# A two-layer decoder on eight cores: three pieces of the delta attention stage stand in another order on TensorE, VectorE and ScalarE

## The chip, the cores and the metric

One Trainium2 chip, eight cores, each with its own TensorE (matrix products), VectorE, ScalarE, GpSimd and SyncE (which issues the DMAs here). All eight cores run the same program. The time is the device time of the slowest core in microseconds.

## The reference, cut to what matters

The model is a post-norm decoder of two layers on `x` of 4 x 512 x 512 float32, with `ctx` of the same shape. Each of its six blocks is added to its input and layer-normed. The change concerns the fourth block only, a gated delta rule with 16 heads of 128:

```python
mixed = hidden_states @ W_qkv                       # q, k, v of 16 heads x 128
mixed = silu(conv(mixed, 4 taps, causal, per channel))
q, k, v = split(mixed)
q = l2norm(q) * DK ** -0.5;  k = l2norm(k)
beta = sigmoid(hidden_states @ W_b)
g = -exp(A_log) * softplus(hidden_states @ W_a + dt_bias)
def step(S, inp):                                   # over the 512 tokens
    S = S * exp(g_t)
    delta = (v_t - k_t @ S) * b_t
    S = S + outer(k_t, delta)
    o_t = q_t @ S
o = o * silu(hidden_states @ W_z)
o = o * rsqrt(mean(o * o) + eps) * norm_weight
return o @ W_out
```

## The kernel before

`delta_attention` holds this block. The recurrence is computed in chunks of 128 tokens, `C` = 4 chunks to a sequence. There are 16 heads and 4 sequences; an iteration of the main loop takes one head and `S` = 2 of the sequences ("pairs" 0 and 1, the index `s`), so there are `PAIRS` = 32 of them, two to a head: the even one takes sequences 0 and 1, the odd one 2 and 3. Three things run interleaved, at different depths of the pipeline, with names that the loop gives them:

- `a` = it: projection, convolution and turning of k and v. `products(s, which, steps)` issues the matmuls of `project` (K0 is k of pair 0, V1 is v of pair 1; four steps each, one per 128 input channels, into one PSUM bank per pair). On ScalarE `tap` takes the first tap out of the bank, on VectorE `conv_taps` adds three, ScalarE's `tanh` and VectorE's `silu` follow. `turn_k`, `gram` and `turn_v` on TensorE transpose k, build the Gram matrix and transpose v; `turned_v` on ScalarE writes `v_tok`. `scaled_gram` on VectorE (its last instruction is L1945, which writes `n_t`, shown as `x_tok`) gives the matrix to invert.
- `n` = it - 3: the triangular inverse. Blocks of 32 x 32 on the diagonal are solved by GpSimd, once for a head, that is for two iterations. They go there by DMA through HBM: `grams_of`, `blocks_of`, GpSimd's `solve`, `inverses_of`, `inverse_of` on SyncE. `turned_inverse` (L1957) waits on VectorE for them, and then levels 5 and 6 double the blocks with `off_left` and `off_both` on TensorE, `double5`, `decayed_left` and `double6` on VectorE.
- `r` = it - 4: the scan over the four chunks, in the order `weigh` (TensorE), `weighted` (ScalarE), `grow` (TensorE), `carry` (VectorE), `recall` (TensorE), `remain` (VectorE), and the next `weigh`.

Every engine works through its own list in order; the list is written by hand in the loop bodies, one loop per engine, and steps wait for each other by semaphores. An instruction that waits holds up all behind it on its engine. The queries and the gate `z` of a head are made in its even and its odd iteration (`own_queries`, `own_gates`).

For what follows: before the change the head of an iteration is, on TensorE, half of K0, `weigh` of chunk 0, the other half of K0, `grow`, half of K1, `turn_v` of the previous iteration's pair 1 and `recall`. The first `weigh` waits for `u_decay`, the last product of `double6` of the previous iteration. `tanh` of V1 belongs to the previous iteration as well.

## Time and profile before

| | |
|---|---|
| three timed runs | 2206.44, 2359.51, 2362.31 us, median 2359.51 |
| the profiled execution | 2203.16 us, span 2201.6 us on the slowest core |
| the eight cores' spans | 2182.3 to 2201.6 us, mean granted clock 0.908 to 0.916 |
| the delta stage's loop | about 906 to 2026 us of the span |

Times in rows are microseconds from the start of the span. A row of a timeline is a run of like instructions: start, length, engine, line, operation, written tile <- read tiles, size, count, and in brackets how long the engine stood idle before it and what ended that. The length of a run of matmuls holds the drain of the last one; the next starts before it is over. `x4` of matmuls are two instructions of float32, which the trace shows as two each.

### The profile page before, as it was taken

The numbers are of one execution on the slowest core, as the hardware profiler recorded it, in microseconds if no ns is written. First come the engines' busy times: TensorE is split into PE (matmuls) and PEld (weight loads), VectorE is DVE, ScalarE is ACT, GpSimd is POOL, SyncE is SP. The second block draws the span as 40 slices with busy tenths as digits, with TensorE's granted clock in tenths as the row PEclk, the third lists the DMA queues.
The fourth block names the chain that finished last, engine by engine and source line by source line (L and its number), as shares of the span: only waits on it lengthen the run. The fifth ranks groups of instructions, "written<-read, shape, count | busy, mean of one in ns | idle before, by whom it ended". The sixth has DMA issues, their size and how long they took to land. (4 is left out here: it accounts for less than half of the span.)

```text
span 2201.6 us, 41169 instructions; the slowest of 8 cores (2182.3 to 2201.6 us)
## 1 busy us (share of the span) xinstructions
PE 1818.4 (83%) x11560; PEld 1113.2 (51%) x11560; DVE 1371.6 (62%) x2910; ACT 1152.7 (52%) x2868; POOL 537.4 (24%) x1160
## 2 busy tenths in 40 slices
PE   6999968888565565687999999999999989968875
PEld 2444424443233332444666666666666666656552
DVE  0544356677556775565677877777787777834235
ACT  1111126755556565465666777667677767733111
POOL 1101101111011211033244433334444333440000
PEclk9999979998778887998999999999999999955987
DMA  7000015100100000212212222221222222113800
GB/s 217 19 20 1 0 42 170 39 30 30 24 1 1 1 1 1 56 45 61 57 27 64 53 58 61 64 52 35 61 53 58 62 64 45 23 39 102 250 0 10
DMA packets 145773, 109.78 MB, mean 50 GB/s; under 512 B 110736, under 2 KB 120336, under 8 KB 142224
## 3 DMA queue, kind: packets, MB, share of 16 engines
q1 hardware_dynamic: 143824, 97.43, 16.3%
q10 hardware_dynamic: 1728, 9.71, 1.5%
q8 instruction: 101, 1.65, 0.3%
q14 instruction: 120, 0.98, 0.2%
HBM read 97.52 MB, written 9.04 MB: 48 GB/s over the span
## 5 line engine op out<-in xcount | busy, mean ns | idle before, releaser
L1419 PE MATMUL bank<-da_x_t,da_weights 128*128 128x512 f32 x1024 | 492.6, 605 | 0.8 <-ACT da_k_tok L1647 0.8
L1849 POOL TENSOR_TENSOR da_outer_product<-da_blocks_inv,da_blocks_in 128x126 f32<-128x126 f32 (+22 forms) x496 | 188.5, 380 | 527.8 <-DMA da_blocks_in<-da_grams 455.3
L1419 PEld LDWEIGHTS bank<-da_x_t,da_weights 128*128 128x128 f32 x1024 | 178.3, 194 | 132.6 <-issue 130.5
L1853 POOL TENSOR_TENSOR da_blocks_inv<-da_blocks_inv,da_outer_product 128x126 f32<-128x126 f32 (+22 forms) x496 | 193.4, 390 | 71.1
L1914 DVE SCALAR_TENSOR_TENSOR da_k_feat<-bank,da_taps,da_k_feat 128x511 f32<-128x511 f32 (+2 forms) x192 | 143.5, 747 | 42.6 <-ACT da_k_feat L1656 29.0
L1914 DVE SCALAR_TENSOR_TENSOR da_v_feat<-bank,da_taps,da_v_feat 128x511 f32<-128x511 f32 (+2 forms) x192 | 142.9, 744 | 14.5 <-ACT da_v_feat L1656 0.6
L1718 ACT ACTIVATE da_rest<-bank,da_scales 128x128 f32<-128x128 f32 x192 | 61.8, 364 | 151.4 <-PE bank L1501 150.5
L830 PE MATMUL bank<-w_tern,tf_xq_t 128*128 128x352 bf16 x512 | 106.6, 366 | 35.3 <-DVE tf_h L1018 35.3
L529 ACT ACTIVATE xa_probs<-bank,xa_neg_max 128x512 f32<-128x512 f32 x128 | 87.1, 685 | 80.1 <-DVE xa_neg_max L613 76.3
L613 DVE TENSOR_REDUCE xa_neg_max<-bank 128x1 f32<-128x512 f32 x128 | 82.3, 685 | 66.0 <-PE bank L450 65.8
L1465 PE MATMUL bank<-da_t,x_tok 32*32 32x32 f32 (+1 forms) x1536 | 70.0, 211 | 49.7 <-DVE da_t L1957 49.5
L802 POOL TENSOR_TENSOR tf_h<-tf_h,tf_down_norm 128x1408 f32<-128x1408 f32 x16 | 50.5, 3159 | 230.5 <-ACT tf_square L915 230.5
L460 PE MATMUL bank<-squares,xa_probs 128*128 128x128 f32 x512 | 75.9, 294 | 35.4 <-DVE xa_probs_t L625 30.7
L460 PEld LDWEIGHTS bank<-squares,xa_probs 128*128 128x128 f32 x512 | 58.9, 148 | 89.6 <-issue 89.6
L830 PEld LDWEIGHTS bank<-w_tern,tf_xq_t 128*128 128x128 bf16 x512 | 55.1, 112 | 82.2 <-issue 46.1
L450 PE MATMUL bank<-xa_ctx_tok,xa_x_scaled 64*128 64x512 f32 x256 | 81.8, 722 | 15.8 <-DMA xa_ctx_tok<-ctx_dram 12.9
L1465 PEld LDWEIGHTS bank<-da_t,x_tok 32*32 32x32 f32 (+1 forms) x1536 | 62.2, 124 | 58.7 <-issue 53.2
L1501 PEld LDWEIGHTS bank<-da_rhs,da_u 128*128 128x128 f32 x384 | 59.8, 210 | 57.8 <-issue 55.9
L1501 PE MATMUL bank<-da_rhs,da_u 128*128 128x128 f32 x384 | 74.1, 320 | 17.9 <-DVE da_rhs L2022 17.7
L1701 ACT ACTIVATE da_diff<-da_diff,da_cum 128x128 f32<-128x128 f32 x256 | 81.0, 388 | 0.1
L1507 PEld LDWEIGHTS bank<-da_rest,da_k_tok 128*128 128x128 f32 x384 | 62.0, 208 | 37.4 <-issue 35.9
L1692 ACT ACTIVATE da_v_tok<-bank,da_root 128x128 f32<-128x128 f32 x256 | 72.7, 365 | 15.6 <-PE bank L1444 15.6
(338 smaller groups left out, 3933.5 us busy)
## 6 DMA issues: line engine op xcount, KB each, us to landing
da_weights<-qkvz_dram SPq DMA_DIRECT2D x16, 1024.0 KB, 5.4
da_diff<-da_decay_sums SPq DMA_DIRECT2D x32, 512.0 KB, 5.0
da_blocks_in<-da_grams SPq DMA_DIRECT2D x32, 256.0 KB, 3.9
raw<-gate_t_dram ACTq DMA_DIRECT2D x4, 1408.0 KB, 16.2
la_x_t<-x_t_dram SPq DMA_DIRECT2D x4, 1024.0 KB, 11.3
x_tok<-x_dram SPq DMA_DIRECT2D x1, 4096.0 KB, 31.1
xa_ctx_tok<-ctx_dram SPq DMA_DIRECT2D x16, 256.0 KB, 2.9
xa_ctx_t<-ctx_tiles_dram SPq DMA_DIRECT2D x16, 256.0 KB, 2.7
```

The lines of the kernel that those rows point to most:

```text
L450: mm = pe.matmul(score_bank(j, g)[:, :], x_scaled[t % 2][rows, j * P:(j + 1) * P], ctx_tok[t % 2][rows, :], start=True, stop=True)
L460: mm = pe.transpose(turn_bank[g][:, j * P:(j + 1) * P], probs[t % 2][:, g, j, n * P:(n + 1) * P], ident)
L529: act.activation(probs[t % 2][:, g, j, :], score_bank(j, g)[:, :], ACT.Exp, bias=neg_max[t % 2][:, j, g:g + 1], accum_out=total[t % 2][:, ...
L613: dve.tensor_reduce(neg_max[t % 2][:, j, g:g + 1], score_bank(j, g)[:, :], AX.X, ALU.max, negate=True) \
L830: mm = pe.matmul(psum[k % 2 * 2 + up][:, 0:CHUNK], xq_t[s][:, c, :], gate_w(c, up, k), start=c == 0, stop=c == KT - 1)
L1419: mm = pe.matmul(project_bank[s][:, :], weights[h % 2][:, c, K + n, :], x_t[:, c, b, :], start=c == 0, stop=c == KT - 1)
L1465: mm = pe.matmul(out[right, c * z:(c + 1) * z], n_t(i, s)[left, c, right], t_[left, s, c, 0:z], start=True, stop=True)
L1501: pe.matmul(second[s], inverse(i, s)[:, c, :], rhs[s][:, :] if c else v_tok[i % VALUES][:, s, 0, :], start=True, stop=True).then_inc(*pe_s ...
L1701: did = act.activation(d_t(i, s)[:, c, :], d_t(i, s)[:, c, :], ACT.Relu, scale=-1.0, bias=cum[:, h, b * C + c:b * C + c + 1])
L1849: pool.tensor_tensor(product, blocks_inv[:, 0:m, j:j + 1].to_broadcast(shape), blocks_in[:, j:j + 1, after].to_broadcast(shape), ALU.mult) \
L1853: pool.tensor_tensor(blocks_inv[:, 0:m, after], blocks_inv[:, 0:m, after], product, ALU.subtract) \
L1914: dve.scalar_tensor_tensor(conv[:, k:SEQ], project_bank[s][:, 0:SEQ - k], taps[:, h, (K + n) * TAPS + 3 - k:(K + n) * TAPS + 4 - k], conv[ ...
```

## The change

Six moved calls, in three lists. On TensorE all four steps of K0 come ahead of the first `weigh`, and the first half of K1 between `weigh` and `grow`. On ScalarE the `tanh` of V1 comes ahead of the `weighted` of chunk 0. On VectorE `conv_taps` of V1 comes ahead of `double6`, and `silu` of V1 ahead of `carry` of chunk 0.

```diff
--- before.py
+++ after.py
@@ -1555,15 +1555,14 @@
                     if it == SOLVED:
 
                         pe.wait_ge(own_in, 32 * B)
-                    products(0, 0, 0, 1)
+                    products(0, 0, 0, 1, 2, 3)
                     scan(r, weigh, 0)
-                    products(0, 0, 2, 3)
+                    products(1, 0, 0, 1)
                     scan(r, grow, 0)
                     if it == 0:
                         decay_sums()
                         turn_sums()
                         pe.wait_ge(*act_pre.now(0, "cum_rows"))
-                    products(1, 0, 0, 1)
                     if has(a - 1):
                         turn_v(a - 1, 1)
                     scan(r, recall, 1)
@@ -1771,9 +1770,10 @@
                     if it == SOLVED:
                         act.wait_ge(*dve_pre.now(0, "beta_rest"))
                         act.wait_ge(own_in, 32 * B)
+                    if has(a - 1):
+                        tanh(a - 1, 1, 1, "v")
                     scan(r, weighted, 0)
                     if has(a - 1):
-                        tanh(a - 1, 1, 1, "v")
                         turned_v(a - 1, 0)
                     if has(a):
                         tap(a, 0, 0, "k")
@@ -2044,9 +2044,9 @@
                             for s in range(S):
                                 step(i, s, *args)
 
-                    scan(r, carry, 0)
                     if has(a - 1):
                         silu(a - 1, 1, 1, "v")
+                    scan(r, carry, 0)
                     if has(a):
                         conv_taps(a, 0, 0, "k")
                     scan(r, remain, 1)
@@ -2075,9 +2075,9 @@
                         silu(a, 0, 1, "v")
                         if a % 2 == 0:
                             silu_q(a // 2)
-                    scan(n, double6)
                     if has(a):
                         conv_taps(a, 1, 1, "v")
+                    scan(n, double6)
                     if has(r):
                         output(r)
                     if has(n):
```

TensorE's list where an even iteration ends and an odd one starts, or the other way round (L1419 is `project`, L1444 `turn_v`, L1501 `weigh`, L1507 `grow`, L1513 `recall`):

```order
 L1490 MATMUL bank<-da_q_own,da_k_feat 128x64 x2
 L1444 MATMUL bank<-squares,da_v_feat 128x128 x4
-L1419 MATMUL bank<-da_x_t,da_weights 128x512 x2
-L1501 MATMUL bank<-da_v_tok,da_u 128x128 x2
-L1419 MATMUL bank<-da_x_t,da_weights 128x512 x2
-L1507 MATMUL bank<-da_rest,da_k_tok 128x128 x2
-L1419 MATMUL bank<-da_x_t,da_weights 128x512 x2
+L1419 MATMUL bank<-da_x_t,da_weights 128x512 x4
+L1501 MATMUL bank<-da_v_tok,da_u 128x128 x2
+L1419 MATMUL bank<-da_x_t,da_weights 128x512 x2
+L1507 MATMUL bank<-da_rest,da_k_tok 128x128 x2
 L1444 MATMUL bank<-squares,da_v_feat 128x128 x4
 L1513 MATMUL bank<-da_state,da_k_feat 128x128 x2
```

The first four K0 matmuls are in one piece, and nothing but the weighing's two stand between them and K1's; between the growth and the value turn there is no projection any more.

VectorE's list at the end of an even iteration and the start of an odd one (L1983 and L1985 `double6`, L1914 the taps, L2035 `output`, L1995 and L1998 `end_invert`, L2028 `carry` of chunk 0, L1922 the silu), before:

```order
L1983 TENSOR_TENSOR da_u<-da_u,da_diff 64x4x64
L1985 TENSOR_TENSOR da_u<-bank,da_diff 64x4x64
L1983 TENSOR_TENSOR da_u<-da_u,da_diff 64x4x64
L1985 TENSOR_TENSOR da_u<-bank,da_diff 64x4x64
L1914 SCALAR_TENSOR_TENSOR da_v_feat<-bank,da_taps,da_v_feat 128x511
L1914 SCALAR_TENSOR_TENSOR da_v_feat<-bank,da_taps,da_v_feat 128x510
L1914 SCALAR_TENSOR_TENSOR da_v_feat<-bank,da_taps,da_v_feat 128x509
L2035 TENSOR_TENSOR x_tok<-bank,da_o_state 128x128
L1995 TENSOR_TENSOR da_p_t<-bank,da_diff 128x64 x2
L1998 TENSOR_TENSOR da_p_t<-da_p_t,squares 128x128
L2028 COPY da_state<-bank 128x128 x2
L1922 SCALAR_TENSOR_TENSOR da_v_feat<-da_half_tanh,da_v_feat 128x512
```

and with the change:

```order
L1914 SCALAR_TENSOR_TENSOR da_v_feat<-bank,da_taps,da_v_feat 128x511
L1914 SCALAR_TENSOR_TENSOR da_v_feat<-bank,da_taps,da_v_feat 128x510
L1914 SCALAR_TENSOR_TENSOR da_v_feat<-bank,da_taps,da_v_feat 128x509
L1983 TENSOR_TENSOR da_u<-da_u,da_diff 64x4x64
L1985 TENSOR_TENSOR da_u<-bank,da_diff 64x4x64
L1983 TENSOR_TENSOR da_u<-da_u,da_diff 64x4x64
L1985 TENSOR_TENSOR da_u<-bank,da_diff 64x4x64
L2035 TENSOR_TENSOR x_tok<-bank,da_o_state 128x128
L1995 TENSOR_TENSOR da_p_t<-bank,da_diff 128x64 x2
L1998 TENSOR_TENSOR da_p_t<-da_p_t,squares 128x128
L1922 SCALAR_TENSOR_TENSOR da_v_feat<-da_half_tanh,da_v_feat 128x512
L2028 COPY da_state<-bank 128x128 x2
```

V1's three taps have changed places with the four products of level 6, and V1's silu with the two state copies.

ScalarE's list there, before and with the change (L1718 is `weighted`, L1662 `tanh`, L1692 `turned_v`, L1656 `tap`; with the change the same functions are one line higher):

```order
L1684 ACTIVATE da_root<-da_sums,columns 128x8
L1751 ACTIVATE da_o_state<-bank,da_own_decay 128x128
L1718 ACTIVATE da_rest<-bank,da_scales 128x128 x2
L1662 ACTIVATE da_half_tanh<-da_v_feat 128x512
L1692 ACTIVATE da_v_tok<-bank,da_root 128x128 x4
```

```order
L1683 ACTIVATE da_root<-da_sums,columns 128x8
L1750 ACTIVATE da_o_state<-bank,da_own_decay 128x128
L1661 ACTIVATE da_half_tanh<-da_v_feat 128x512
L1717 ACTIVATE da_rest<-bank,da_scales 128x128 x2
L1691 ACTIVATE da_v_tok<-bank,da_root 128x128 x4
```

The tanh stands ahead of the two weighted rests; what follows is as it was. GpSimd's and SyncE's lists are the same in both.

## Rows read from the trace of the kernel before

**Rows 1.** The page, part 1: busy us, share of the span, instructions.

```profile
PE 1818.4 (83%) x11560; PEld 1113.2 (51%) x11560; DVE 1371.6 (62%) x2910; ACT 1152.7 (52%) x2868; POOL 537.4 (24%) x1160
```

**Rows 2.** Waits from 955 to 2000 us: us in total, times, longest us.

```profile
DVE da_t L1957 <- DMA da_u<-da_inverses: 60.3, 16, 12.4
...
PE bank L1465 <- DVE da_t L1957: 49.5, 15, 12.8
...
PE bank L1501 <- DVE da_rhs L2022: 17.2, 31, 0.6
```

**Rows 3.** Timeline of SyncE's DMA issues, one head's way to GpSimd and back.

```profile
1537.35 1.78 SPq L1303 DMA_DIRECT2D da_grams<-x_tok  x4
...
1542.78 1.10 SPq L1313 DMA_DIRECT2D da_blocks_in<-da_grams  x2
...
1580.76 1.25 SPq L1322 DMA_DIRECT2D da_inverses<-da_blocks_inv  x2
...
1584.14 1.78 SPq L1333 DMA_DIRECT2D da_u<-da_inverses  x4
```

**Rows 4.** Timeline of GpSimd: the first instruction of that head's solve.

```profile
1547.66 0.24 POOL L1849 TENSOR_TENSOR da_outer_product<-da_blocks_inv,da_blocks_in 128x31 f32<-128x31 f32 x1 [26.96 <-DMA da_blocks_in<-da_grams]
```

**Rows 5.** Timeline of VectorE: transposes of an earlier head; Gram matrix and transposes of this.

```profile
1204.53 1.33 DVE L1957 STREAM_TRANSPOSE da_t<-da_u 32x256 f32<-32x256 f32 x3 [0.45 <-DMA da_u<-da_inverses]
...
1536.52 0.69 DVE L1945 TENSOR_TENSOR x_tok<-bank,da_scales 128x512 f32<-128x512 f32 x1 [0.31 <-DVE da_scales L1937]
...
1588.76 1.33 DVE L1957 STREAM_TRANSPOSE da_t<-da_u 32x256 f32<-32x256 f32 x3 [3.93 <-DMA da_u<-da_inverses]
```

**Rows 6.** Timeline of TensorE: start of an odd iteration, then of an even one.

```profile
1507.21 1.88 PE L1419 MATMUL bank<-da_x_t,da_weights 128*128 128x512 f32 x4
...
1508.93 0.61 PE L1501 MATMUL bank<-da_v_tok,da_u 128*128 128x128 f32 x4
...
1511.09 0.61 PE L1507 MATMUL bank<-da_rest,da_k_tok 128*128 128x128 f32 x4
...
1514.01 0.63 PE L1444 MATMUL bank<-squares,da_v_feat 128*128 128x128 f32 x4 [0.59 <-ACT da_v_tok L1692]
...
1517.41 0.72 PE L1501 MATMUL bank<-da_rhs,da_u 128*128 128x128 f32 x4 [0.60 <-DVE da_rhs L2022]
...
1543.85 0.61 PE L1507 MATMUL bank<-da_rest,da_k_tok 128*128 128x128 f32 x4
...
1549.31 0.72 PE L1501 MATMUL bank<-da_rhs,da_u 128*128 128x128 f32 x4 [0.53 <-DVE da_rhs L2022]
```

**Rows 7.** Timeline of VectorE at the same two places.

```profile
1507.99 0.42 DVE L1985 TENSOR_TENSOR da_u<-bank,da_diff 64x256 f32<-64x256 f32 x1
...
1508.33 2.45 DVE L1914 SCALAR_TENSOR_TENSOR da_v_feat<-bank,da_taps,da_v_feat 128x511 f32<-128x511 f32 x3
...
1511.58 0.52 DVE L2028 COPY da_state<-bank 128x128 f32<-128x128 f32 x2
...
1514.55 2.45 DVE L1914 SCALAR_TENSOR_TENSOR da_k_feat<-bank,da_taps,da_k_feat 128x511 f32<-128x511 f32 x3 [0.79 <-ACT da_k_feat L1656]
...
1546.45 2.46 DVE L1914 SCALAR_TENSOR_TENSOR da_k_feat<-bank,da_taps,da_k_feat 128x511 f32<-128x511 f32 x3 [0.91 <-ACT da_k_feat L1656]
```

**Rows 8.** Timeline of ScalarE in the odd iteration.

```profile
1510.91 1.28 ACT L1662 ACT_TABLE_LOAD   x1 [0.88 <-DVE da_v_feat L1914]
1512.20 0.63 ACT L1662 ACTIVATE da_half_tanh<-da_v_feat 128x512 f32<-128x512 f32 x1
1512.74 1.13 ACT L1692 ACTIVATE da_v_tok<-bank,da_root 128x128 f32<-128x128 f32 x4
```

**Rows 9.** TensorE's row behind a wait; stretches: busy (instructions), granted clock, DMA, GB/s.

```profile
1590.34 0.87 PE L1465 MATMUL bank<-da_t,x_tok 32*32 32x32 f32 x32 [3.11 <-DVE da_t L1957]
...
1524.90:1537.20 12.30, 12.09 (x141) 1.00 0.01 2
...
1590.10:1604.10 14.00, 13.76 (x141) 0.88 0.01 4
```

## The prediction

> **What bounds the kernel now.** I read the views in this order: engine shares, the waits of the delta stage, then the timelines of two neighbouring iterations on every engine. By the shares TensorE is busiest, 83% of the span [rows 1]. In the stage that changes it is nearly full; at the places that change it has small waits: 17.2 us in 31 waits for a right-hand side in front of a later weighing [rows 2], and 0.59 us for `v_tok` in front of the second value turn [rows 6].
>
> The waits say something else about what sets the pace. VectorE's transposes of the inverses' diagonal blocks (L1957) wait for their DMA 16 times, 60.3 us together [rows 2]. There are 16 heads, so this is once per head, in every odd iteration. TensorE waits 49.5 us, 15 times, for those transposes [rows 2]. GpSimd, which solves the blocks, stood idle for 26.96 us ahead of the head shown [rows 4]: it is not short of time, it is started late.
>
> One head shows the whole loop. The scaled Gram matrix `n_t` of an odd iteration's second pair is written by VectorE from 1536.52 to 1537.21 [rows 5]. SyncE sends it out at 1537.35 and fetches it back as blocks at 1542.78 [rows 3]; GpSimd starts at 1547.66 [rows 4]; the inverses leave at 1580.76 and come back from 1584.14 [rows 3]; the transposes start at 1588.76, having waited 3.93 us, and take 1.33 us [rows 5]. From the Gram matrix to the end of the transposes that is 1590.09 - 1537.21 = **52.9 us in which no instruction of TensorE, and nothing that this change moves, is a link**. Then the odd iteration runs on from the level 5 doublings to its own second Gram matrix, which starts the next round: 12.3 us in the stretch 1524.90 to 1537.20, 14.0 us in 1590.10 to 1604.10 [rows 9]. The loop closes on itself. Its period, from the transposes at 1204.53 to those at 1588.76 [rows 5], six heads later, is 384.23 / 6 = 64.0 us, and a wait for the DMA stands in it every time, the smallest that I found being 0.45 us [rows 5]. So TensorE's order within the 50 us or so decides nothing as long as it arrives at the level 5 doublings before the blocks do.
>
> **What the change does to an odd iteration.** Three queues change around the boundary between iterations; all of it lies between one head's second Gram matrix and the next arrival of blocks. It adds and removes no instruction and no DMA, and SyncE's and GpSimd's queues are as before.
>
> TensorE: one pair of matmuls of the projection takes 1508.93 - 1507.21 = 1.72 us [rows 6], a weighing or growth 0.44 us (start of the next work; the rows' 0.61 holds the drain). K0 now runs through: 1507.21 + 3.44, the first weighing at 1510.65 instead of 1508.93, half of K1 after it, growth at 1510.65 + 0.44 + 1.72 = 1512.81 instead of 1511.09, and the value turn straight behind it at 1513.25 if its inputs are there, instead of 1514.01 [rows 6].
>
> VectorE: V1's taps no longer wait behind the four level 6 products, which end at 1508.41; the taps (2.45 us) began at 1508.33 [rows 7]. About 2 us of products change places with them, so the taps start near 1506.3 and end near 1508.7. The last of the products then ends near 1510.4, and the weighing that needs it stands at 1510.65 for the first pair and 0.22 later for the second. **This is what I cost at nothing, and its cover is thin**: 0.25 to 0.5 us; if it is gone, the weighings slip by what is missing, and the K1 matmuls queued behind them too. The tanh of V1, now ahead of the weighted rests on ScalarE, needs those taps only. Its table load (1.28 us) began at 1510.91, right behind the taps, and it at 1512.20 [rows 8]; it can now begin near 1510.1 and end near 1510.7. The rests need the weighing, about 1511.1, so nothing queued behind that tanh is late. `v_tok` then runs from 1511.8 instead of 1512.74 [rows 8] and ends by 1512.9, ahead of the turn at 1513.25. The 0.59 us wait is gone. VectorE's silu of V1 fits between the end of the previous iteration's work (near 1511.4) and the state copies, which wait for the growth and now start at 1512.81 + 0.49 = 1513.30 (they came 0.49 behind it before, 1511.09 to 1511.58, [rows 6, 7]). With 0.52 us for the copies, K0's taps start at 1513.82 instead of 1514.55 [rows 7], so 0.73 us sooner. Everything behind them, the second weighing at 1517.41 with its 0.60 us wait included [rows 6], hangs on them and comes about 0.7 us sooner, and that wait stays.
>
> **An even iteration** has no wait at the value turn. Growth goes from 1543.85 to 1545.57 [rows 6]; the state copies, 0.49 behind, end at 1546.58; K0's taps, which began at 1546.45 [rows 7], are 0.13 us later. So is the weighing at 1549.31 with its 0.53 us wait [rows 6]. What is late next is the state copy: it takes the place of the missing K0 tap on ScalarE. The sum per head is **-0.7 + 0.1 = -0.6 us for TensorE on its way to the level 5 doublings**.
>
> **What becomes of it.** There TensorE meets the loop. The 0.6 us go into the wait for the transposes, which was 3.11 us in the head shown [rows 9] and becomes about 3.7. The 12.3 us behind it hold no moved instruction. The first three iterations and the last four have no scan or no projection next to it; at the very start the first K1 matmuls fill a wait for the decays, but the first tap on ScalarE waits for the same sums as before. Time gained: 0 us of 16 x 0.6. The bounds of this term: 0, if all 16 waits stay; and if no wait for blocks were ever last, all the small waits, (0.59 + 0.60 + 0.53) x 14 = 24 us.
>
> There is a cost on the other side. The 141 matmuls behind the 3.11 us wait ran at a mean granted clock of 0.88, which means part of the stretch at the lower of the two levels, 1.2 GHz, and took 14.00 us; the same 141 in the head before, at 1.00 (2.4 GHz throughout), took 12.30 [rows 9]. A longer wait in front gives more heads this loss of 1.7 us, and these 14 us are links of the loop. The trace has both kinds of head, so the extra loss is between none and 1.7 x 10 = 17 us; with 0.6 us more I take one or two further heads, +2 us, near the lower end as the ordinary wait is below 3 us (rival B has its mean). The Trainium skill, TensorE: Matmul & The Clock Gate, section HAM oscillation, says the same of a loop whose matmuls wait for DMAs: it starts each burst with a throttled clock. It speaks against this change; taken strictly it would put the loss at the upper end, near 2220.
>
> So 2203.2 + 0 + 2 = **about 2205 us**. 2203.16 us is the profiled execution's own time (span 2201.6). The three timed runs are 2206.44, 2359.51 and 2362.31; the profiled execution belongs with the first. The change has no hold on which group a run falls in. The forecast is made for executions like the profiled one; a median that falls in the other group would stand near 2360 with no more difference between the kernels.
>
> **Rivals.**
>
> A: *TensorE is the bound and its waits pay.* For it: 83% busy, and waits of 0.6 us at the very place. The Trainium skill, Trace Analysis, section Identifying the Most-Contended Engine, says to improve the engine with the highest occupancy first; TensorE's weight loads are 51% and VectorE 62% [rows 1]. Against: the 16 DMA waits. If the transposes' wait were only apparent, 0.6 x 14 = 8 us come out: 2195; with every small wait gone, 2179. Neither is over 2%. Chance 0.10, of which 0.03 is for more than 2% through something that I don't see.
>
> B: *The level 6 products are late.* They now stand behind V1's taps, and the first weighing waits for them. If the taps start no sooner than before, at 1508.33 [rows 7], because they wait for ScalarE's tap of V1 and that for the last V1 matmul, they end at 1510.8 and four products of about 0.45 us at 1512.6; the weighing then comes at 1512.6 and not at 1510.65. Growth, state and K0's taps slip by these 1.95 us: the odd iteration loses 1.95 - 0.73 = 1.2 us, the even one, with the same slip less its larger spare, about 1 us. It decides from the point where both together exceed the wait for blocks, (60.3 - 12.4 - about 12 for the last head) / 14 = 2.6 us in an ordinary head [rows 2]. At 2.2 us it is just hidden; if the taps wait one microsecond more in each iteration, (4.2 - 2.6) x 14 = 22 us come out, 2227; with two more, 50 us, 2255. For it: the thin cover of 0.25 us. Against: in the head shown VectorE, not V1's bank, is what the taps waited for. Chance 0.07, 0.04 of it over 2%.
>
> C: *More cold heads*, the upper end above, 2210 to 2220. Chance 0.13.
>
> D: *No change beyond the 2 us*, the forecast. Chance 0.70. Its own range, with run to run differences such as 2203 against 2206 and the 2182 to 2202 us of the eight cores: 2196 to 2215.
>
> The time is that of D. For executions of the profiled kind A and C widen it to 2192 to 2222. The recorded range must hold the median whichever group it falls in; so it goes from 2192 up to 2362 plus the same 10 us, 2372. A comparison of this kernel tells about 2% from no change. Faster by more than that 0.03, within 0.93, slower 0.04.
>
> **What the changed profile should show.** The first weighing 3.4 us behind K0's start, in one piece with it (step on TensorE). No wait for `v_tok` at the turn in odd iterations, and still 0.5 to 0.6 us for the right-hand side: right for both. No wait of the first weighing for `da_u`; if there is one, B. The 16 waits of L1957 grown from 60.3 to about 70 us and the period still 64 us: right; a sum below 60, with a shorter period, would be A. Heads whose 141 matmuls run below clock 1.00: a few more than now. I am wrong if the stretch from the second Gram matrix to the transposes changes length, since I treat its DMAs and GpSimd's solve as untouched.

## The result and the profile after

The changed kernel takes 2221.59 us in the median of 16 runs (2215.57 to 2335.67), the kernel before 2211.62 us in 16 (2202.49 to 2362.31). The ratio is **1.0042, interval 1.0025 to 1.0059**: slower by about 9 us (5.5 to 13). I had forecast no change beyond 2 us. Executions in which the cores of one die ran at a clearly lower clock than the others are left out of every ratio and mean below; the high ends of both ranges are of that kind.

The profiled execution took 2225.35 us, its span is 2223.8 us. The page, part 1, of the changed kernel (busy us, share, instructions), to be read beside [rows 1]:

```profile
PE 1863.5 (84%) x11560; PEld 1141.8 (51%) x11560; DVE 1368.1 (62%) x2910; ACT 1156.5 (52%) x2868; POOL 539.5 (24%) x1160
```

TensorE has the same instructions and is busy 45 us longer; the other engines are as before. But this page is of core 7, which ran two long stretches at a granted clock of 0.81 (last section). On cores 0 to 5 TensorE is busy for 1828 to 1838 us, where the eight cores of the kernel before have 1811 to 1821: some 17 us longer. More busy time for the same instructions means that some of them ran more slowly. The waits of core 1 from 955 to 2000 us, beside [rows 2] (total us, times, longest):

```profile
DVE da_t L1957 <- DMA da_u<-da_inverses: 64.4, 16, 12.3
...
PE bank L1465 <- DVE da_t L1957: 51.9, 18, 12.9
...
PE bank L1501 <- DVE da_rhs L2022: 13.6, 31, 0.6
...
PE bank L1501 <- DVE da_u L1985: 2.4, 3, 1.5
...
PE bank L1444 <- ACT da_v_tok L1691: 0.7, 3, 0.3
```

The 16 waits for the blocks are there and have grown, as said. The wait for `v_tok` is down to 0.7 us in all; on core 1 of the kernel before it was

```profile
PE bank L1444 <- ACT da_v_tok L1692: 13.2, 17, 3.7
```

An odd iteration on core 2, TensorE first, then VectorE (start, length):

```profile
1246.59 3.60 PE L1419 MATMUL bank<-da_x_t,da_weights 128*128 128x512 f32 x8
1250.03 0.78 PE L1501 MATMUL bank<-da_v_tok,da_u 128*128 128x128 f32 x4
1250.64 1.89 PE L1419 MATMUL bank<-da_x_t,da_weights 128*128 128x512 f32 x4
1252.37 0.61 PE L1507 MATMUL bank<-da_rest,da_k_tok 128*128 128x128 f32 x4
1252.81 0.60 PE L1444 MATMUL bank<-squares,da_v_feat 128*128 128x128 f32 x4
...
1256.14 0.72 PE L1501 MATMUL bank<-da_rhs,da_u 128*128 128x128 f32 x4 [0.44 <-DVE da_rhs L2022]
```

```profile
1249.57 0.42 DVE L1985 TENSOR_TENSOR da_u<-bank,da_diff 64x256 f32<-64x256 f32 x1
...
1252.86 0.51 DVE L2028 COPY da_state<-bank 128x128 f32<-128x128 f32 x2 [1.38 <-PE bank L1507]
1253.29 2.44 DVE L1914 SCALAR_TENSOR_TENSOR da_k_feat<-bank,da_taps,da_k_feat 128x511 f32<-128x511 f32 x3
...
1263.80 1.33 DVE L1957 STREAM_TRANSPOSE da_t<-da_u 32x256 f32<-32x256 f32 x3 [3.61 <-DMA da_u<-da_inverses]
```

K0 runs in one piece (x8), the weighing starts 3.44 us behind its start, and the value turn follows the growth with no wait. From K0's start to the second weighing it is 1256.14 - 1246.59 = 9.55 us; before it was 1517.41 - 1507.21 = 10.20 [rows 6]. That is -0.65 us, forecast -0.7; the means over the middle heads are 9.63 and 10.23, so -0.60. The last level 6 product ends at 1249.99. The first pair's weighing, at 1250.03, doesn't need it, but the second pair's does, and it is held up a little: the two weighings take 1250.64 - 1250.03 = 0.61 us instead of 0.44. So it is in every odd iteration of the middle heads, with 0.67 us in the mean. The thin cover held for the first pair and not quite for the second.

**Where the time goes.** The table has means over the middle 14 heads of every core: the period; L, from the end of an odd iteration's second Gram matrix to the end of the transposes of its blocks; L2, from there to the next such Gram matrix; the heads of 14 whose L2 is over 13.2 us ("slow heads"); those of 14 in which the clock record has part of L2 at 1.2 GHz ("cold heads"); and the waits in front of L1465 (TensorE) and L1957 (VectorE). Of the changed kernel and of dve_act_only cores 0 to 5 are in it, since 6 and 7 ran parts of the stage at a granted clock of 0.81 (last section). The versions below the first two are explained with the experiments. Numbers with "again" are of a second profile of the same kernel.

```
                  period    L     L2   slow  cold  wait PE  wait VectorE
before             63.95  51.03  12.92  3.4   3.4   1.35    2.35
after              64.74  51.21  13.52  7.7   7.7   2.01    3.06
after, again       64.55  51.13  13.40  7.2   7.2   1.97    3.03
pe_only            64.72  51.64  13.09  7.4   0.1   0.13    0.51
dve_act_only       63.82  50.95  12.86  2.8   2.8   1.06    1.97
after_fill1        63.47  50.64  12.78  2.2   2.2   0.73    2.58
after_fill1 again  63.36  50.60  12.75  2.2   2.2   0.69    2.56
before_fill1       63.56  50.67  12.86  3.9   1.4   0.40    2.03
after_fill2        64.11  51.08  13.04  4.8   1.5   0.62    2.99
before_short       61.50  47.96  13.49   -    0     0       0
after_short        61.29  47.76  13.49   -    0     0       0
before_opt         65.81  53.17  12.59  3.9   3.9   0       0
after_opt          64.87  52.15  12.75  5.4   5.6   0       0.04
before_gramA       62.25  50.76  11.59  0.1   0.6   0.42    1.23
after_gramA        62.04  50.55  11.64  0.4   1.6   0.59    1.50
after_gramA again  61.97  50.49  11.57  0.5   1.0   0.54    1.44
before_gramB       63.21  52.07  11.15  0     0     0       0.06
after_gramB        62.45  51.41  11.04  0     0     0.02    0.16
```

TensorE's wait grew by 0.66 us per head, and instead of being free it lengthened the stretch behind it: L2 by 0.60 us, 8.4 us in 14 heads; L by 0.18, 2.5 us. In these two kernels the slow heads and the cold heads are the same ones. A head at full clock has an L2 of 12.45 us (before) and 12.41 (after), a cold one 14.37 and 14.45. So 4.3 more cold heads at 2.0 us each are the whole growth of L2.

Two heads on core 1 show what a longer wait does. TensorE's row behind the wait, and the stretch behind that with its busy time, instructions and granted clock (of the changed kernel):

```profile
1457.69 0.87 PE L1465 MATMUL bank<-da_t,x_tok 32*32 32x32 f32 x32 [0.71 <-DVE da_t L1957]
...
1712.11 1.32 PE L1465 MATMUL bank<-da_t,x_tok 32*32 32x32 f32 x32 [2.12 <-DVE da_t L1957]
```

```profile
1457.43:1469.79 12.36, 12.10 (x142) 1.00 0.01 3
1711.85:1726.97 15.12, 14.87 (x136) 0.77 0.01 2
```

After 0.71 us of waiting the granted clock stays at 1.00, 2.4 GHz throughout. After 2.12 us it is 0.77, so part of the stretch ran at 1.2 GHz, the first 32 small matmuls take 1.32 us instead of 0.87, and the stretch is 2.8 us longer. Over all heads (eight cores of before, six of after), slow heads by the wait in front of them, with the mean L2:

```
wait, us   <1      1-1.5   1.5-2   2-2.5   2.5-3   3-4     over 4
slow       0 of 71 7 of 41 13 / 19 7 / 13  17 / 23 21 / 21 8 of 8
L2, us     ~12.5   12.66   13.50   13.43   13.99   14.67   14.74
before has 54      23      7       7       8       13 (3 and over)
after has  17      18      12      6       15      16
```

The two last lines are the change: heads with less than 1 us of wait go from 48% to 20%, those with 2.5 us or more from 19% to 37%. That a wait of 1.5 us is enough was already to be read in the kernel before. Its waits that lie far under the 3.11 us of [rows 9] have slow heads behind them as well; one on its core 1:

```profile
1460.38 0.87 PE L1465 MATMUL bank<-da_t,x_tok 32*32 32x32 f32 x32 [1.45 <-DVE da_t L1957]
```

```profile
1460.04:1474.16 14.12, 13.78 (x142) 0.88 0.00 1
```

### The profile page after: what moved, and what is told of

It is laid out like the page before. It is cut to its first block and busy times, and to the rows that moved or that the text cites. A ratio compares the mean times of both kernels' runs of the same rounds, so it can differ in the third digit from the quotient of the medians.

```text
span 2223.8 us, 41169 instructions; the slowest of 8 cores (2188.7 to 2223.8 us)
## 1 busy us (share of the span) xinstructions
PE 1863.5 (84%) x11560; PEld 1141.8 (51%) x11560; DVE 1368.1 (62%) x2910; ACT 1156.5 (52%) x2868; POOL 539.5 (24%) x1160
## 5 line engine op out<-in xcount | busy, mean ns | idle before, releaser
L1419 PE MATMUL bank<-da_x_t,da_weights 128*128 128x512 f32 x1024 | 509.7, 628 | 0.6 <-ACT da_k_tok L1646 0.6
L1419 PEld LDWEIGHTS bank<-da_x_t,da_weights 128*128 128x128 f32 x1024 | 187.4, 201 | 154.1 <-issue 152.1
L1914 DVE SCALAR_TENSOR_TENSOR da_v_feat<-bank,da_taps,da_v_feat 128x511 f32<-128x511 f32 (+2 forms) x192 | 143.3, 746 | 23.4 <-ACT da_v_feat L1655 8.1
L1914 DVE SCALAR_TENSOR_TENSOR da_k_feat<-bank,da_taps,da_k_feat 128x511 f32<-128x511 f32 (+2 forms) x192 | 143.2, 746 | 17.6 <-ACT da_k_feat L1655 3.9
L1465 PE MATMUL bank<-da_t,x_tok 32*32 32x32 f32 (+1 forms) x1536 | 71.7, 214 | 48.6 <-DVE da_t L1957 48.6
L1465 PEld LDWEIGHTS bank<-da_t,x_tok 32*32 32x32 f32 (+1 forms) x1536 | 63.7, 126 | 57.8 <-issue 51.8
L1501 PEld LDWEIGHTS bank<-da_rhs,da_u 128*128 128x128 f32 x384 | 62.1, 218 | 53.2 <-issue 51.4
L1501 PE MATMUL bank<-da_rhs,da_u 128*128 128x128 f32 x384 | 76.7, 329 | 11.4 <-DVE da_rhs L2022 11.2
L1507 PEld LDWEIGHTS bank<-da_rest,da_k_tok 128*128 128x128 f32 x384 | 64.2, 215 | 38.2 <-issue 36.7
```

What stands on the lines that cost most here:

```text
L1419: mm = pe.matmul(project_bank[s][:, :], weights[h % 2][:, c, K + n, :], x_t[:, c, b, :], start=c == 0, stop=c == KT - 1)
L1465: mm = pe.matmul(out[right, c * z:(c + 1) * z], n_t(i, s)[left, c, right], t_[left, s, c, 0:z], start=True, stop=True)
L1501: pe.matmul(second[s], inverse(i, s)[:, c, :], rhs[s][:, :] if c else v_tok[i % VALUES][:, s, 0, :], start=True, stop=True).then_inc(*pe_s ...
L1914: dve.scalar_tensor_tensor(conv[:, k:SEQ], project_bank[s][:, 0:SEQ - k], taps[:, h, (K + n) * TAPS + 3 - k:(K + n) * TAPS + 4 - k], conv[ ...
```

## The experiments

A kernel's time is that of its slowest core, and the eight cores of one run lie 20 us and more apart, so a ratio leaves some 0.4% open. For the pairs that had to be told apart I also took the **median core's span** of each run, and its mean over the runs of the kernel, against that of the kernel before, measured at the same time, with a 95% interval:

```
                  against before, us       ratio of the times, interval
after, again        +8.0 +- 2.0            1.0024  0.9991 to 1.0057
pe_only            +20.4 +- 3.6 (2 runs)   -
dve_act_only        -3.8 +- 3.5            0.9959  0.9908 to 1.001
after_fill1         -4.6 +- 3.3            0.9991  0.9948 to 1.0034
after_fill1 again   -3.0 +- 2.4            1.0009  0.9964 to 1.0053
before_fill1        -4.2 +- 3.0            0.9972  0.9917 to 1.0027
after_fill2         +7.3 +- 2.6            1.003   1.0007 to 1.0053
before_short       -54.4 +- 2.7            0.9707  0.964 to 0.9774
after_short        -55.8 +- 4.9            0.9695  0.9628 to 0.9762
before_opt         +22.6 +- 3.9            1.0064  1.0018 to 1.011
after_opt          +12.2 +- 2.7            1.0     0.9957 to 1.0044
before_gramA       -20.4 +- 2.6            0.9919  0.9878 to 0.9961
after_gramA        -24.2 +- 2.2            0.9889  0.9849 to 0.9928
after_gramA again  -24.9 +- 3.2            0.9876  0.9823 to 0.9928
before_gramB        -4.2 +- 2.0            0.995   0.9937 to 0.9962
after_gramB        -16.4 +- 2.2            0.9903  0.9888 to 0.9918
```

**The theory** is the clock: the 0.65 us that TensorE wins per head turn into waiting, more heads then start the stretch from level 5 on at 1.2 GHz, and that stretch is a link of the loop through GpSimd. **The rivals**: one of the three moved lists costs the time by itself, by a new wait; or TensorE sets the pace after all.

**The parts alone.** pe_only moves only TensorE's list, dve_act_only only VectorE's and ScalarE's:

```diff
 (before.py, TensorE's list: pe_only)
-                    products(0, 0, 0, 1)
+                    products(0, 0, 0, 1, 2, 3)
                     scan(r, weigh, 0)
-                    products(0, 0, 2, 3)
+                    products(1, 0, 0, 1)
                     scan(r, grow, 0)
...
-                    products(1, 0, 0, 1)
```

> TensorE's reorder alone (K0 whole ahead of the first weighing), VectorE and ScalarE as before. Theory 1, the wait for the blocks and the clock behind it: the changed kernel reached the level 5 doublings 0.6 us sooner, so the wait there grew, more heads ran their next 12 us partly at the lower clock, and these 12 us are in the loop. Here the rests come later and hold up V1's tanh, v_tok and K0's tap, so TensorE arrives 0.8 us (odd) and 1.4 us (even) later than before: the waits mostly vanish, fewer heads than before have a stretch above 13.2 us between transposes and Gram matrix (before: about 4 of 15 per core, with the change about 9), and what is lost is the part of 2.2 us per head that exceeds the old wait: ratio to before 1.000 to 1.006. Theory 2, the order on TensorE itself costs (the weighing 1.7 us later delays the chain): at or above the changed kernel's 1.004, with as many slow stretches as that one has.

> VectorE's and ScalarE's moves alone, TensorE as before. The first weighing now waits for the late level 6 products in odd iterations (about 1.5 us), but K0's taps still start sooner. Theory 1: TensorE arrives at the level 5 doublings 0.2 to 0.4 us sooner than before, so ratio 1.001 to 1.003, slow stretches between 4 and 9 of 15. Theory 2 (TensorE's order is the cause): 1.000 and about 4 slow stretches. Theory 3 (the late products are the cause): at least 1.004, with a wait of the weighing for da_u of over 1 us in each odd iteration.

The waits of core 1, pe_only and then dve_act_only:

```profile
PE bank L1444 <- ACT da_v_tok L1691: 42.0, 28, 3.7
...
PE bank L1465 <- DVE da_t L1956: 29.6, 12, 12.5
```

```profile
PE bank L1465 <- DVE da_t L1958: 38.2, 12, 12.5
PE bank L1501 <- DVE da_u L1986: 30.1, 45, 1.5
```

TensorE's list alone costs the most, 20 us by the median core of two runs, some 0.9%, where up to 0.6% was expected: it comes to the value turn before ScalarE has written `v_tok`, and waits for it 28 times in 32 iterations, 1.5 us each. In the changed kernel this wait is gone (0.7 us in all), so it can't be what the change costs. It is a loss of another kind: pe_only has next to no wait for the blocks in its middle heads and only 0.1 cold heads of 14; its 7.4 slow heads are slow at full clock, because TensorE comes late to the doublings, 0.92 us behind the end of the transposes in the mean, where the changed kernel starts 0.26 us behind it. One head of core 1, VectorE's transposes, TensorE's first doublings, and the stretch:

```profile
1391.83 1.32 DVE L1956 STREAM_TRANSPOSE da_t<-da_u 32x256 f32<-32x256 f32 x3
...
1394.54 0.89 PE L1465 MATMUL bank<-da_t,x_tok 32*32 32x32 f32 x32
```

```profile
1393.15:1407.02 13.87, 13.87 (x158) 1.00 0.01 3
```

L is 0.6 us longer as well, in its last piece, since VectorE too often comes behind the blocks. So slow heads tell of the clock only where the cold ones say the same.

The other two lists alone cost nothing (-3.8 us), where I had expected 1.001 to 1.003. There I missed the detail: the weighing waits 45 times for the level 6 product, 0.67 us each, since TensorE comes to it before the products that now stand behind the taps; TensorE reaches the blocks later, not sooner, waits 1.06 us instead of 1.35, and has fewer cold heads. So neither part alone does what the whole does: together they make TensorE early, and early is what brings the cold heads.

**The wait filled.** In the odd iteration TensorE repeats the four Gram matmuls of pair 0 into the same bank before the ones that count: work with no use, in front of the wait for the blocks. fill1 does it once, fill2 twice.

```diff
 (def gram; after_fill1, and the same in before.py: before_fill1)
+                    for _ in range(1 if i % 2 and s == 0 and i >= SOLVED else 0):
+                        for c in range(C):
+                            pe.matmul(turn_bank[:, c * P:(c + 1) * P], keys(i, s, c), keys(i, s, c), start=True, stop=True)
                     for c in range(C):
```

> The changed kernel with four extra 128x128 matmuls (0.88 us, the Gram matrix of pair 0 computed twice) in odd iterations, directly in front of the level 5 doublings, where TensorE waits for the blocks. Theory 1: the wait is filled by more than the 0.6 us it had grown; slow stretches go back to about 4 or 5 of 15 per core, and the time to that of the kernel before: ratio 0.998 to 1.002, so about 8 us below the changed kernel though it does more work. Theories 2 and 3: the work is hidden or added, 1.004 to 1.010.

> The kernel before with the same four extra matmuls in odd iterations. Theory 1: the wait shrinks from 1.4 us to 0.6 us in the middle; slow stretches fall from 4 to 2 or 3 of 15 per core, 0 to 5 us less, ratio 0.997 to 1.001, the loss in heads whose wait was shorter than 0.88 us taking part of it back. If TensorE were the bound: 0.88 x 14 = 12 us more, 1.0055.

> The changed kernel with eight extra matmuls (1.76 us) in odd iterations in front of the level 5 doublings, twice the earlier dose. Theory 1: hardly a slow stretch is left that stands behind a wait, but in about half of the heads the extra work is longer than the wait it fills (2.0 us in the mean, under 1 us in a quarter) and delays the doublings by up to 1 us: the same time as with one dose or up to 5 us more, ratio 0.998 to 1.004. A theory without the clock: 14 x (1.76 less what is hidden) on top of the changed kernel, above 1.006.

This is the experiment that decides. TensorE gets more to do, and the changed kernel gets **faster**: its wait falls from 2.0 to 0.7 us, its cold heads from 7.7 to 2.2 and its period from 64.74 to 63.47 us, 0.74 of it in L2. Core 1 of after_fill1:

```profile
DVE da_t L1960 <- DMA da_u<-da_inverses: 52.5, 16, 11.7
...
PE bank L1468 <- DVE da_t L1960: 28.8, 9, 12.4
```

With the wait filled the change costs nothing: -4.6 us for the changed kernel, -4.2 for the one before. Without it, it costs 8. The ratios of the times alone, 0.9991 against 1.0042, have intervals that overlap, so I ran both again side by side:

> The changed kernel once more, beside the three below. Ratio to before 1.002 to 1.006; 7 to 9 of 14 middle heads of a core with a stretch above 13.2 us from the blocks' arrival to the Gram matrix.

> The changed kernel with the 0.88 us of extra matmuls in the wait, once more. Theory 1 (the clock behind the wait): 0.996 to 1.000 and 6 to 12 us below after_again, 2 to 4 slow stretches of 14. Theories 2 and 3 (the new order costs by itself): at or above after_again.

By the time of the slowest core they are not parted (1.0024 and 1.0009); by the median core it is +8.0 +- 2.0 against -3.0 +- 2.4, and period and slow heads repeat to 0.2 us and 0.5 heads. In before_fill1 the slow heads did not fall to 2 or 3 as expected; the cold ones did, to 1.4, and the other 2.5 are at full clock with TensorE late.

fill2 came out 12 us above fill1 by the median core, where up to 5 were expected. It is no matter of the clock: only 1.5 of its 4.8 slow heads are cold. TensorE now comes 0.68 us behind the end of the transposes (0.35 in fill1), and a head at full clock takes 12.89 us instead of 12.53. Twice the filler is longer than the wait in too many heads.

One thing remains. Filling also shortened L by 0.57 us in the changed kernel, in which TensorE is no link by my account. GpSimd's part of L, from its first instruction to the issue of the inverses, is 33.4 us with and without filler; the difference lies in the rest, where the DMAs are under way, 17.8 against 17.2 us. Why they are quicker stays open.

**A faster solve.** GpSimd's inner loop leaves out most of its work (the inverses stay incomplete), so that the blocks are there before TensorE:

```diff
-m, after = j // 2 + 1, slice(j + 1, Z0)
+m, after = 1, slice(j + 1, Z0)
```

> The kernel before with a shorter solve on GpSimd: each of its 62 steps treats one row instead of 1 to 16 (the inverses are left incomplete, so part of the computation is missing). The steps' number and the DMAs stay. Theory 1 (the loop Gram matrix, DMA, solve, DMA, doublings sets the pace): the solve takes about 23 us and not 33, the waits for the blocks disappear (from 19 us in the 14 middle heads of a core to under 2), the slow stretches behind them too, and TensorE becomes the bound: about 2.0 us less per head, 2180, ratio 0.985 to 0.989. Rival (GpSimd's loop is hidden anyway): no difference.

> The changed kernel with the same shorter solve (the same part of the inverses left out). Theory 1: with the loop out of the way the 0.6 us per head that TensorE gains by the change come out: 8 us less than before_short, ratio to before 0.981 to 0.986. Theory 2 or 3 (the new order costs by itself): at or above before_short.

The waits of core 1, before_short and then after_short:

```profile
PE bank L1465 <- DVE da_t L1957: 6.7, 4, 3.4
```

```profile
PE bank L1465 <- DVE da_t L1957: 9.4, 4, 4.8
```

The loop through GpSimd sets the pace: shortened, 54 and 56 us come off; in before_short 32 of them in the 13 periods of the middle heads (2.45 each) and 12 in the periods on either side (65.3 to 60.7 and 62.3 to 54.7 us), and the first blocks are there 8 us sooner, all of which I had left out of the expected size. With no wait for the blocks there is no cold head, and the change costs nothing either. But it pays 0.2 us per head, not the 0.6 that I had expected: in before_short the wait for `v_tok`, which the change removes, is hardly there (0.05 us per head, 0.62 in the kernel before), and the odd iteration's way from K0 to the second weighing is 9.63 us before the change and 9.40 with it.

**Versions that shorten the loop.** If L2 is a link of the loop, then what stands ahead of the second Gram matrix in it can be moved behind it. opt changes all three lists: V0's second half ahead of the level 5 doublings on TensorE, `expo` and V0's tap ahead of `weighted` of chunk 2 on ScalarE, `scaled_gram` ahead of V0's taps on VectorE; gramA moves only ScalarE's `expo` ahead of its `weighted` of chunk 2, and VectorE's `scaled_gram` ahead of `decayed_left`; gramB moves `scaled_gram` ahead of the taps of V0 too.

```diff
 (opt, TensorE)
+                    products(0, 1, 2, 3)
                     scan(n, off_left, 5)
                     scan(r, weigh, 2)
-                    products(0, 1, 2, 3)
 (gramA, ScalarE and VectorE)
+                    if has(n):
+                        expo(n, 0)
                     scan(r, weighted, 2)
...
-                    if has(n):
-                        expo(n, 0)
...
                         conv_taps(a, 0, 1, "v")
+                        scaled_gram(a, 1)
                     scan(n, decayed_left)
                     if has(a):
-                        scaled_gram(a, 1)
```

> The same edit on the kernel before. Theory 1: nearly as fast; where no wait for the blocks is left TensorE's 0.6 us per head show, so up to 8 us above after_opt: ratio 0.986 to 0.994. Theories 2 and 3: below after_opt.

> The changed kernel with work taken out of the stretch between the blocks' arrival and the next Gram matrix: V0's second half in front of the level 5 doublings on TensorE, the first exponential of the decays and V0's tap in front of the weighted rests of chunk 2 on ScalarE, the second Gram matrix's scaling in front of V0's taps and of the decayed left half on VectorE. Theory 1: that stretch falls from 12.4 us to 9 to 10, TensorE has 1.7 us more work in front of the wait, which then nearly vanishes together with the slow stretches; period 64.7 to about 62, 35 to 40 us less than the changed kernel: 2180 to 2190, ratio 0.984 to 0.990. Rival (the stretch is bound by TensorE's order, or something else there waits instead): ratio above 0.998.

opt failed: the wait for the blocks is gone, but because TensorE is late for it. Half of V0 had covered the way from the weighing over the rests to the growth. Without it, on core 5 of after_opt:

```profile
1330.16 0.71 PE L1501 MATMUL bank<-da_rhs,da_u 128*128 128x128 f32 x4
1331.25 0.72 PE L1507 MATMUL bank<-da_rest,da_k_tok 128*128 128x128 f32 x4 [0.39 <-ACT da_rest L1717]
```

The growth starts 1.09 us behind the weighing, where 0.44 is the work. L is 52.15 and 53.17 us, since it now ends when TensorE and VectorE come and not when the blocks do. Both missed what was expected of them. The change is worth 0.94 us per head here, with TensorE waiting for no blocks: its way from K0 to the second weighing is 0.44 us shorter in odd iterations and 0.32 in even ones. Both have cold heads, 3.9 and 5.6 of 14, with no wait for the blocks at all. So this wait is not the only thing that brings the clock down; what does it here stays open.

> The same edit on the kernel before. Its loop is 50.6 + 11.6 us as in after_gramA, where TensorE had 0.59 us of wait left in the mean; without the change's 0.6 us TensorE arrives just as the blocks do, so the period is the same to 0.3 us higher: 0 to 5 us above after_gramA_again, ratio 0.987 to 0.994. If the change saves nothing once its wait is gone: equal to or below after_gramA_again.

> The changed kernel with TensorE's list untouched and the next Gram matrix pulled forward on the two other engines: the first exponential of the decays in front of the weighted rests of chunk 2 on ScalarE, the scaling of the second Gram matrix in front of the decayed left half on VectorE (still behind V0's taps). Theory 1: the stretch from the blocks' arrival to the Gram matrix falls by 1.1 us (from 12.4 to 11.3 where the clock is full), and this comes out once per head: 14 x 1.1 = 16 us less than the changed kernel, ratio to before 0.995 to 0.999. The wait of TensorE for the blocks falls by the same 1.1 us, and with it the slow stretches, another 4 to 8 us: 0.991 to 0.997 in all. Rival (the rest of the loop slips by as much): 1.002 to 1.006.

> The same edit on the kernel before. Theory 1: as fast as the changed kernel with it, or up to 3 us slower (the difference of 0.16 us per head that the two short solves had): ratio 0.981 to 0.990.

> The same with the second Gram matrix's scaling in front of V0's taps too. Theory 1: the stretch falls to about 10 us, the wait for the blocks (2.0 us in the middle) vanishes in most heads, slow stretches under 2 of 15; the loop, 51.1 + 10, is then as short as TensorE's own 61.3 us per head that the kernels with the short solve had: 14 x 3 = 40 us less, ratio 0.980 to 0.988. Rival: V0's taps and all behind them are 1.7 us late and the weighing waits for the level 6 products: above 0.995.

> The changed kernel with the Gram matrix pulled forward on ScalarE and VectorE, behind V0's taps, once more: 0.985 to 0.992, almost no slow stretch.

gramA leaves TensorE's list alone and takes 1.3 us (before) and 1.9 us (after) out of L2. Of the 1.9 us, 1.0 is the shorter stretch itself (12.41 to 11.44 us at full clock); the rest is cold heads, 1.6 and 1.0 of 14 instead of 7.7 and 7.2. The waits of core 1 of after_gramA, and a stretch behind one of them:

```profile
DVE da_t L1957 <- DMA da_u<-da_inverses: 45.6, 16, 11.6
...
PE bank L1465 <- DVE da_t L1957: 33.8, 13, 12.1
```

```profile
1256.25:1267.54 11.29, 11.29 (x139) 1.00 0.02 6
```

The wait for the blocks is still there in most heads, 0.6 us long in the mean now, and behind such a wait the clock stays up. **after_gramA beats both kernels**: 0.9889 and 0.9876 of the kernel before, 24 and 25 us by the median core, and more than the 0.991 expected at best. gramB takes another 0.4 to 0.6 us from L2 and loses 0.9 to 1.3 in L: TensorE and VectorE are too late for the blocks, and both fell short of the 0.980 to 0.990 expected. There the change pays, -16.4 against -4.2 us, 12 us in 14 heads or 0.87 each. In gramA it pays about 4 us (-24.5 against -20.4), within the two intervals of 2.2 to 3.2 us not much more than nothing.

## Why the prediction was wrong

**The step that failed is the clock term**, "one or two further heads, +2 us, near the lower end as the ordinary wait is below 3 us". It was 4.3 further heads of 14 and 8.4 us of L2. The mechanism was the one named, its place too, and the price per head nearly: 1.7 us was given, and a cold head's L2 is 2.0 us longer. The count was mis-sized. I had taken it from one head with 3.11 us of wait [rows 9] and put the ordinary wait "below 3 us" down as harmless. It is not: 37 of the 55 heads with waits of 1.5 to 3 us ran part of the stretch at 1.2 GHz. The distribution of the waits over all heads and cores of the kernel before would have shown it: 54 of 112 heads stood under 1 us and 23 between 1 and 1.5, where 0.6 us more moves many to the costly side. Even so, each of its waits moved up by the forecast 0.6 us gives, at its own rates, 2.4 further heads, and by the measured 0.66 us 3.2. The rest of the 4.3 (3.9 in the second profile) I can't derive.

What the other steps did:

- **TensorE's -0.7 and +0.1 us**: right, near enough. The odd iteration measured -0.60 in the mean; the even one went from 9.34 to 9.37 us. The wait in front of L1465 grew by 0.66 in the mean, forecast 0.6.
- **No gain, since it is absorbed in the wait for the blocks**: right as far as the gain goes. With the wait filled, the two kernels are 0.4 us apart (1.2 with the repeat), inside their intervals.
- **The level 6 products' cover**, costed at nothing: half right. It held for the first pair; the second pair's weighing is late, 0.2 us in every odd iteration, which takes back part of the -0.7. Besides, there are 3 waits for `da_u` on core 1, 2.4 us. Both are far from the 2.6 us per head that rival B needs.
- **The wait for `v_tok` gone, that for the right-hand side unchanged**: the first right, the second 13.6 us instead of 17.2, so 0.44 instead of 0.55 each.
- **Waits of L1957 about 70 us with the period still 64.0**: on core 1 64.4, and 70.3 in the second profile; the period did not stay. It is 64.74.
- **The stretch from Gram matrix to transposes unchanged**: near enough, 51.03 to 51.21 us, but these 2.5 us in 14 heads have no cause shown.
- **Rival A**, TensorE as the bound, fell: TensorE with more work was not slower but faster. The rule quoted there, to improve the engine with the highest occupancy first (the Trainium skill, Perfetto Trace Analysis, section Identifying the Most-Contended Engine), does not speak for this rival. The same section judges TensorE by its share of peak FLOPs and its weight loads, not by the busy share of its matmuls. By the loads, 51% against 83% for the matmuls, it stands behind VectorE's 62% [rows 1], and gramA, which moves work on VectorE and ScalarE alone, won 24 us.
- **Rival C**, more cold heads with 2210 to 2220 us at a chance of 0.13, is what came, by its mechanism; the median lies just above its range. The Trainium skill's section on HAM oscillation (TensorE: Matmul & The Clock Gate), by which a loop whose matmuls wait for DMAs starts its bursts throttled, deserved more weight than the lower end of its range; the trace agrees with it in 7.7 of 14 heads, not in all.

The time itself, 2221.59, lies in the range of 2192 to 2372, but that says little: the range is so wide only because two of the three timed runs of the kernel before stood near 2360, and of the 2192 to 2222 given for runs like the profiled one it is the very end. A change of 0.4% is in the class that had 0.93. What was wrong is the sign and the size within it: the median of the kernel before in the same runs was 2211.62, 8 us above its profiled time, and the changed one 10 above that.

## What to carry to other kernels

Time won on an engine that then waits is not free of charge where the engine has a clock to lose: before an edit is priced at nothing, list the waits that it lengthens over all iterations and cores, and see behind which of them the same work ran longer. If a loop through a DMA and another engine sets the pace, look for what stands between its arrival and its next departure and move the departure forward (gramA, -1.1%), even if the busiest engine's list stays as it is. And where a kernel's time is that of the slowest of eight cores, the median core's span parts versions that the time doesn't.

## What the hardware showed that I had not expected

Behind waits of 1.5 to 3 us TensorE lost some 2 us in 37 of 55 heads, behind waits under 1 us in none of 71. Useless matmuls put into the wait are repaid: four more of them per head brought a period of 63.4 us instead of 64.6.

In the profile of the changed kernel cores 6 and 7 ran two long stretches at a granted clock of neither 1.00 nor a mix of full and half. Core 7, and core 5 of the same die over the same time (busy time, instructions, clock):

```profile
1480.00:1560.00 80.00, 80.00 (x529) 0.81 0.26 72
```

```profile
1480.00:1560.00 80.00, 77.28 (x654) 1.00 0.25 68
```

Nearly all runs of four projection matmuls there take 2.28 us, where they take 1.88 at 1.00: 1.21 times as long, near 1/0.81 = 1.23. The Trainium skill (TensorE: Matmul & The Clock Gate, section Seeing it yourself) tells of a limiter that grants a whole die 13/16, that is 0.81. The size agrees; the extent doesn't, as core 5 ran at 1.00 and core 4 at 0.98. Other runs of this kernel without such a pair took the same 2218 us, and runs of the other versions had them as well, so it isn't what the change costs. What sets it off stays open.
